# Another order of the norm's statistics, the attention add and the exps in the feed-forward's step

**Trace summary.** One profiled execution on the slowest core, in us unless ns is written; L12 is line 12 of the kernel. 1 busy time (PEld: TensorE's weight loads), 2 busy tenths in 40 slices (PEclk: granted clock), 3 DMA queues, 4 the chain that ended last, 5 costly groups with the idle time before them and its releaser, 6 DMA issues. The chain is left out here.

```text
span 3953.9 us, 89490 instructions
## 1 busy us (share of the span) xinstructions
PE 3436.5 (87%) x30146; PEld 2459.7 (62%) x30338; DVE 3311.4 (84%) x6733; ACT 2782.4 (70%) x5562; POOL 2314.6 (59%) x2188
## 2 busy tenths in 40 slices
PE   5887798988989989989899889898899898898995
PEld 2443566666666666656666666666666666666663
DVE  7996888889888889878889878889788889888884
ACT  5664577777777777767777767777777777777773
POOL 1221665666666656656666656666566566666661
PEclk8998899999999999999999999999999999999997
DMA  1000200000100000100000100000100000000000
GB/s 53 0 0 9 54 2 0 0 0 5 26 2 0 0 0 5 26 2 0 0 0 5 26 2 0 0 0 5 27 1 0 0 1 5 3 1 0 0 1 22
DMA packets 29153, 28.05 MB, mean 7 GB/s; under 512 B 8596, under 2 KB 26306, under 8 KB 27618
## 3 DMA queue, kind: packets, MB, share of 16 engines
q1 hardware_dynamic: 28898, 24.85, 2.5%
HBM read 22.75 MB, written 2.10 MB: 6 GB/s over the span
## 5 line engine op out<-in xcount | busy, mean ns | idle before, releaser
L1233 POOL TENSOR_TENSOR b_qk<-b_qk,b_other 128x512 f32<-128x512 f32 x768 | 968.6, 1280 | 352.7 <-DVE b_other L932 352.7
L1240 POOL TENSOR_TENSOR b_qk<-b_qk,b_inv 128x512 f32<-128x512 f32 x768 | 780.0, 1047 | 362.5 <-DVE b_inv L983 362.5
L1345 PE MATMUL b_mix<-b_y,b_wvo 128*128 128x128 f32 x6144 | 774.6, 280 | 40.9 <-ACT b_y L1092 40.9
L1345 PEld LDWEIGHTS b_mix<-b_y,b_wvo 128*128 128x128 f32 x6144 | 728.5, 195 | 75.1 <-ACT b_y L1092 75.1
L1073 ACT ACTIVATE b_sq<-b_proj 128x512 f32<-128x512 f32 x768 | 447.9, 600 | 269.2 <-DVE b_other L932 263.6
L1316 PE MATMUL b_turned<-b_probT,b_keys 32*128 32x512 f32 x1536 | 443.0, 698 | 142.7 <-DVE XT L890 142.7
L930 DVE TENSOR_TENSOR b_qk<-b_proj,b_table 128x512 f32<-128x512 f32 x768 | 525.1, 684 | 41.1 <-PE b_proj L1294 10.4
L940 DVE TENSOR_REDUCE b_ss<-b_sq 128x8 f32<-128x512 f32 x768 | 491.2, 670 | 49.6 <-ACT b_sq L1073 31.5
L932 DVE TENSOR_TENSOR b_other<-b_proj,b_table 128x512 f32<-128x512 f32 x768 | 521.7, 679 | 0.0
L1248 POOL TENSOR_TENSOR b_prob<-b_prob,b_total 128x512 f32<-128x512 f32 x384 | 399.9, 1062 | 197.3 <-DVE b_total L1014 197.3
L1084 ACT ACTIVATE b_kT<-b_turned 64x512 f32<-64x512 f32 x768 | 450.3, 586 | 4.6
(11 more groups left out here) (206 smaller groups left out, 6152.1 us busy)
## 6 DMA issues: line engine op xcount, KB each, us to landing
b_wqk<-in_Wqkv_dram SPq DMA_DIRECT2D x6, 1024.0 KB, 5.4
b_wvT<-in_WvT_dram SPq DMA_DIRECT2D x6, 512.0 KB, 7.5
b_wo<-in_Wo_dram SPq DMA_DIRECT2D x6, 512.0 KB, 9.5
a_xin<-in_xT_dram SPq DMA_DIRECT2D x1, 2048.0 KB, 7.8
a_xtok<-in_x_dram SPq DMA_DIRECT2D x8, 256.0 KB, 6.7
out_dram<-c_tok SPq DMA_DIRECT2D x8, 256.0 KB, 2.3
b_wqk<-in_W_dram SPq DMA_DIRECT2D x6, 341.0 KB, 2.9
b_qk_scale<-in_qk_scale_dram SPq DMA_DIRECT2D x6, 128.0 KB, 5.5
```

Of the source, the lines that this page charges most:

```text
L1233: pool.tensor_tensor(qk[:, i, j, :], qk[:, i, j, :], other[:, j, :], ALU.add).then_inc(rope_summed.sem, 1)
L1240: pool.tensor_tensor(x, x, inv[:, i, 8 * j:8 * j + 8].unsqueeze(2).to_broadcast([P, 8, DH]), ALU.mult).then_inc(normed.sem, 1)
L1345: mm = pe.matmul(mix[:, 0, 0:P], wvo[:, 2 * c + h, :], y[:, c, h, :], start=(h == 0 and c == 0), stop=(h == 1 and c == PAIRS - 1))
```

**Starting point.**

| | before |
|---|---|
| median of 3 runs | 3950.36 us (3946.17 to 3951.92) |
| profiled execution, its span | 3955.73 us, 3953.9 us |
| busy TensorE / VectorE / ScalarE / GpSimd | 3436.5 / 3311.4 / 2782.4 / 2314.6 us |
| TensorE idle ahead of the mixing products (L1316), released by the attention add (L890), in all | 142.7 us |

**Task.**

```python
for i in range(DEPTH):                                   # 6
    x = attn_layer(shift_tokens(x), Wqkv[i], q_scale[i], k_scale[i], Wo[i]) + x
    x = ffn_layer(shift_tokens(x), ln_g[i], ln_b[i], W1[i], b1[i], W2[i], b2[i]) + x
# attn_layer: q, k l2-normed per head (16 heads of 64), rotary tables, local windows of 32
#   sim = bq @ bk2 * 8, masked; attn = softmax(sim); out = attn @ bv2; out @ Wo
# ffn_layer: xn = (x - mu) / sqrt(var + 1e-05) * g + bln; a, gate = split(xn @ W1 + b1)
#   a * gelu(gate) @ W2 + b2
```

**Modification.** On VectorE the norm's statistics move from behind the second rotary pair and its reductions to behind the third pair. The attention add moves from behind the last reductions to behind the fourth rotary pair, and the norm's scale follows it there. The low part of the normed tokens is found ahead of the sums of the exps. On ScalarE the third square and the keys' copy go ahead of the norm's root, and both exps go behind both copies of the normed tokens.

```diff
@@ VectorE, a tile's body
                             if l2 and j == 1:
                                 turn_probabilities()
                             if prev and t == 3 and j == 2:
+                                norm_statistics()
+                            if prev and t == 3 and j == 3:
+                                add_attention()
                                 norm_scale()
                             for k in (() , (0, 1), (), (2, 3))[j]:
                                 wait(dve, squared, n, k)
                                 dve.tensor_reduce(ss[:, 8 * k:8 * k + 8], ...
-                            if prev and t == 3 and j == 1:
-                                norm_statistics()
...
                         if not cur:
                             norm_statistics()
                             norm_scale()
-                        add_attention()
+                            add_attention()
...
+                    if prev and t == 3:
+                        wait(dve, f_scaled, it - 1)
+                        dve.tensor_tensor(xn_lo[:, :], xnT, xn_hi[:, :].bitcast(F32), ALU.subtract).then_inc(f_low.sem, 1)
                     if l1:
                         for j in range(2):
                             wait(dve, exped, n - 1, j)
...
-                    if prev and t == 3:
-                        wait(dve, f_scaled, it - 1)
-                        dve.tensor_tensor(xn_lo[:, :], xnT, xn_hi[:, :].bitcast(F32), ALU.subtract).then_inc(f_low.sem, 1)
@@ ScalarE, a tile's body
                     if prev and t == 3:
+                        if cur:
+                            square(2, t)
+                            place_keys()
                         root(ss[:, 32:], inv[:, i, 32:], log[:, 32:], f_norm_step, 3, f_logged, f_rooted, it - 1)
                         if cur:
-                            place_keys()
-                            square(2, t)
                             square(3, t)
...
                             carry()
+                        scale_norm(xn_hi[:, :])
+                        scale_norm(xnT)
+                        if l1:
                             exp(0)
-                        scale_norm(xn_hi[:, :])
-                        if l1:
                             exp(1)
-                        scale_norm(xnT)
                         act.preload_act_table_set("gelu_and_others")
```

**Outcome.** The kernel now needs 4.7% less time.

The changed kernel takes 3764.09 us (3759.44 to 3765.54), against 3950.09 for the kernel before: a ratio of 0.953, 95% interval 0.9518 to 0.9542. That is 186 us less. It lies 49 us above the 3715 predicted, and inside the range of 3675 to 3780.

A forecast was written before the change was run, and what follows sets the result against it. In each sequence's fourth token tile, one chain across four engines sets the time, with VectorE waiting. 47 steps at 5.2 us give 244 us, some 235 after the layers' edges: 3715 us, range 3675 to 3780.

The forecast's parts named there:

- TensorE would also win back its rate: Mixing products and projections behind the add's wait: run at the quicker rate again, saving some 2.5 us more a step.
- The give-back: ScalarE: placing of the first windows queues behind the queries' root, losing about 0.5 us a step.
- the table load: ScalarE: gelu table load follows the exps at about 2050.8 instead of 2056.01, showing a little but ending 5 us earlier.
- The first copy of the normed tokens: ScalarE, fourth token tile: the norm's first copy falls from 2054.03 to about 2048.7.
- The regular step: Fourth token tile of a sequence: VectorE starts the next tile about 5.2 us earlier, in 47 steps.
- the term for the layers' edges: Steps at a layer's edge, carrying weight splits: a little less gain, 244 us becoming some 235.
- the forecast's own way to slower: VectorE awaits the root, scale's multiply grows under GpSimd's adds, late probabilities: 1.3 us a step, 4010 us; slower 0.03.

**Why the prediction was right, and where it fell short.**

**The main cause is the attention add.** In the kernel before, TensorE had finished the scores 10.72 us into a regular feed-forward's step (t = 3, of a layer's fourth to seventh sequence) and stood for the add until 14.07, in order behind work on VectorE that the add did not need. With the add ahead of the norm's scale and of the last reductions the mixing products start at 10.65. With the add alone moved the kernel took 3811.25 us, against 3950.68; with all of the change but the add it took 3895.98; with the whole change 3764.09. The two parts, 139 and 55 us, make 194, near the 186 of the whole.

**The forecast that TensorE would also win back its rate held.** It had put some 2.5 us a step on this, from the same products at 0.59 us a group in one tile and 1.22 behind the wait. That set a later group against a first one: the first group took 0.70 us in that tile and 1.22 behind the wait, the later ones 0.59 and 1.09. The granted clock behind the wait was 0.50, the 1.2 GHz level, and it is 1.00, 2.4 GHz, in the changed kernel. With 26 needless turns in the wait and the add left where it was, the kernel took 3849.24 us: 101 us of gain with the add as late as before. From the first mixing product to the norm's turn back a regular step then took 3.43 us instead of 6.26, so the term was 2.8 us. The Trainium skill, on the page "TensorE: Matmul & The Clock Gate", section "What's actually happening", says that a gate sets the array's clock by how busy it has recently been. By that rule busy work in the wait keeps the rate, and the trace agrees with 1.00 behind the needless turns. The length of the wait alone does not tell which level follows: with the add put back behind the last reductions a wait of 2.69 us was followed by 1.00, and one of 2.67 us in another step by 0.50.

**The give-back was sized well; that the table load came when forecast is luck.** Half a microsecond was to be lost because the placing of the first windows queues behind the queries' root on ScalarE. From the end of the mixing to the norm's turn back it is 1.94 us after the change and 1.43 with the needless turns, where nothing queues: 0.51 us. The gelu table load comes 17.76 us into the step, forecast 17.7, but two misses cancel in it. The first copy of the normed tokens came at 15.26 us, 0.4 earlier than forecast, and the exps behind the copies put the load 2.50 us behind that copy, where the forecast had 2.1. With the exps back between the copies, and the low part of the normed tokens behind their sums, the kernel took 3797.63 us, 33.5 more than with the whole change. In the regular steps most of that is lost rate: the four of 24 that kept the full clock took only some 0.4 us more, the others 1.0 to 1.8.

**The regular step was right: 5.35 us saved, 5.2 forecast.** The failed step was the term for the layers' edges, "less a little", 9 us in the sum. Had all 47 steps saved 5.35 us, the gain would be 251 us; it was 186, so the edges cost 65 (59 between the two profiled executions). Some 40 of the 59 belong to a layer's eighth sequence, whose step grew by 0.99 us, and the tile behind it by 1.58. In that step VectorE splits the next layer's weights, so it was nearly full already and had next to nothing to give. The windows view over that step of the kernel before (26.66 us, VectorE in the third busy column, the granted clock third from the end) and over the tile behind it:

```profile
1524.77:1551.43 26.66, 20.16 (x154) 15.27 (x156) 24.35 (x54) 18.70 (x37) 12.87 (x11) 0.87 0.05 14
1551.43:1566.10 14.67, 14.52 (x143) 10.44 (x143) 14.03 (x28) 10.73 (x23) 8.98 (x9) 1.00 0.01 2
```

and of the changed kernel:

```profile
1462.06:1489.67 27.61, 20.02 (x147) 14.13 (x149) 25.66 (x54) 18.44 (x37) 12.84 (x11) 0.85 0.04 13
1489.67:1505.91 16.24, 16.09 (x149) 12.04 (x149) 14.08 (x28) 10.73 (x23) 9.04 (x9) 0.95 0.01 2
```

VectorE is busy for 24.35 of 26.66 us before and 25.66 of 27.61 after: 1.31 us more work time for the same 54 instructions. The feed-forward's products on TensorE begin 2.9 us earlier in this step, but VectorE comes to the first chunk's product with the value half, which TensorE needs before it starts the third chunk, at 22.83 us, against 22.96. TensorE stands for it twice as long, and behind that it is at half rate. Its timeline there, in the kernel before and in the changed one:

```profile
1548.61 0.47 PE L1362 MATMUL b_scores<-b_xn_hi,b_w_hi 128*128 128x512 f32 x1 [1.50 <-DVE b_hid L992]
```

```profile
1485.78 0.77 PE L1364 MATMUL b_scores<-b_xn_hi,b_w_hi 128*128 128x512 f32 x1 [2.94 <-DVE b_hid L993]
```

From there to the end of the step the granted clock was 1.00 before and is 0.50 now. From VectorE's product to the next tile it takes 4.78 us instead of 3.70, which is more than the whole growth of this step, and the tile behind starts at half rate (0.95 granted over it, against 1.00). So it is in four of the five eighth steps; in the fifth the rate falls later. The kernel with the add alone moved shows the same split at one length of wait, 1.63 us: four eighth steps kept 1.00, took 26.67 us and the tile behind 14.66; one fell to 0.50 and took 27.11, the tile behind 16.49. The prediction had read the regular step alone, where TensorE got its rate back; at the end of the eighth it lost it. No run kept the rate in the changed kernel's eighth step, so what that alone would bring back is not shown.

The other 19 us lie in the steps of a layer's first three sequences, which saved 3.46, 4.19 and 4.88 us. There was less to win back: in the first sequence's step of the kernel before, TensorE waited 2.60 us for the add and ran its first mixing group behind that in 0.70 us, at full rate. What else held these steps back no run shows.

**Where the 1.31 us come from** is the forecast's own way to slower, in another instruction than it named. The scale's multiply was to grow beside GpSimd's adds. It did not, but the instruction ahead of it and the low part of the normed tokens did. Groups of VectorE in the kernel before (busy time in all, mean ns of one):

```profile
L1011 DVE TENSOR_TENSOR b_xn_lo<-b_hid,b_xn_hi 128x512 fp32r<-128x512 f32 x48 | 33.1, 690 | 4.4 <-ACT b_hid L1166 4.4
...
L913 DVE SCALAR_TENSOR_TENSOR b_half<-b_inv 128x4 f32<-128x4 f32 x48 | 7.7, 160 | 6.9 <-ACT b_inv L1119 6.9
```

and in the changed kernel:

```profile
L1006 DVE TENSOR_TENSOR b_xn_lo<-b_hid,b_xn_hi 128x512 fp32r<-128x512 f32 x48 | 53.9, 1123 | 35.9 <-ACT b_hid L1168 35.9
L913 DVE SCALAR_TENSOR_TENSOR b_half<-b_inv 128x4 f32<-128x4 f32 x48 | 31.5, 656 | 0.9 <-ACT b_inv L1120 0.5
```

That is 44.6 us more in these two lines, of which the regular steps hide a part in VectorE's idle time; the scale's multiply gave back 4.7 us. In the eighth step above the low part took 1.53 us instead of 0.68, and the instruction ahead of the multiply 0.67 instead of 0.19: 1.33 us, the whole of what VectorE's work grew by. With the exps back between the copies and the low part behind their sums, the low part took 0.68 us there again, VectorE came to the first chunk's product at 21.8 to 22.3 us, and the five eighth steps took 25.8 to 26.7 us.

**What to carry to other kernels.**

When an engine stands for a short operation, look at what lies ahead of that operation in its own engine's list: moving one add forward, past work that it did not need, brought 139 us here. Count a TensorE wait twice, once for its length and once for the granted clock behind it, read from a window of the trace; 26 needless turns in the wait gave 101 us without touching the wait. And price a saving by the kind of step: where another engine is nearly full, as VectorE in the steps that split weights, the engine that comes sooner only waits longer; here TensorE was at half rate behind that wait, and the steps grew by 0.99 us.

**What the runs showed of the hardware.**

A VectorE instruction with two inputs in SBUF was held here while a GpSimd instruction ran. GpSimd's timeline after the change, in a regular step:

```profile
1950.37 2.52 POOL L1235 TENSOR_TENSOR b_qk<-b_qk,b_other 128x512 f32<-128x512 f32 x2
...
1956.12 4.50 POOL L1242 TENSOR_TENSOR b_qk<-b_qk,b_inv 128x512 f32<-128x512 f32 x4 [3.24 <-DVE b_inv L984]
```

Two tiny VectorE operations of 128x4, of the norm's scale, fell beside those two adds: one took 0.66 us (0.16 on the mean before), the next ran from 1951.71 to 1952.91, to the end of the second add at 1952.89. The low part, moved ahead of the sums of the exps, fell among the four multiplies and took 1123 ns on the mean instead of 690. The rotary operations, with one input in PSUM, took 0.68 us beside GpSimd's work as without it. The Trainium skill, on the page "SBUF — State Buffer", section "SBUF: two separate sides", says that VectorE and GpSimd share a pair of ports, that a VectorE instruction with two SBUF inputs needs it, and that whoever starts first keeps it for the whole instruction; the trace agrees, with ends 0.02 us apart, as for all 45 such multiplies that began under a GpSimd instruction. The forecast had named this for the scale's multiply alone, which lay under a GpSimd add before the change too (1230 ns on the mean, 1134 after); that the new order would put the other two there it had not foreseen.
